# Message passing: products two and four blocks behind the sums, with four sum banks

### What is the reference?

```python
src, dst = incidence[1], incidence[0]
h = node_embedding
for _ in range(DEPTH):            # DEPTH = 3
    msgs = jnp.take(h, src, axis=0)
    msgs = relu(msgs @ W_edge + b_edge)
    agg = segment_sum(msgs, dst, num_segments=N_NODES)
    h = relu(concatenate([agg, h], axis=-1) @ W_agg + b_agg)
```

### What was edited?

The products stand further behind the sums in every engine's turn. On TensorE the edge product moves from one block behind to two, and the message product from two to four. The sums get four PSUM banks in place of two (each of the other two products keeps two), and the columns between the products get four buffers in place of two. ScalarE's and VectorE's steps are moved with them: VectorE's two steps move by one block only. Two waits become explicit (the edge product on the bank that `edge_relu` reads, `edge_relu` on the buffer that `messages` reads).

```diff
-    agg_bank, edge_bank, msg_bank = ([bank[2 * n + k][:, 0:W] for k in range(2)] for n in range(3))
+    agg_bank, edge_bank, msg_bank = ([bank[b][:, 0:W] for b in banks] for banks in ((0, 1, 2, 3), (4, 5), (6, 7)))
...
-        msg_c = [sb(f"mp_msg_cols{k}", [D, W]) for k in range(2)]
+        msg_c = [sb(f"mp_msg_cols{k}", [D, W]) for k in range(4)]
...
-            for n in range(NW - RING, NW + 5):
+            for n in range(NW - RING, NW + 8):
...
-                    for n in range(NW + 4):
+                    for n in range(NW + 6):
...
-                        if n >= 4:
-                            store_messages(n - 4)
+                        if n >= 6:
+                            store_messages(n - 6)
...
-                        reached(pe, h_ok, wins + n - 1)
+                        reached(pe, h_ok, wins + n - 3)
...
                     def edge_product(n, r, j):
                         pe.wait_ge(h_ok, wins + n + 1)
+                        reached(pe, u_ok, wins + n - 1)
...
                     def turn(do):
                         do(0, sum_edges)
-                        do(-1, edge_product)
-                        do(-2, messages)
+                        do(-2, edge_product)
+                        do(-4, messages)
                     blocks(pe, turn, MSGS)
...
                     def edge_relu(n, r, j):
                         act.wait_ge(u_mm, wins + n + 1)
-                        nc.scalar.activation(msg_c[r % 2][:, :], edge_bank[r % 2], ACT.Relu, bias=bias_edge[:, 0:1]).then_inc(u_ok, 1)
+                        reached(act, m_mm, wins + n - 3)
+                        nc.scalar.activation(msg_c[r % 4][:, :], edge_bank[r % 2], ACT.Relu, bias=bias_edge[:, 0:1]).then_inc(u_ok, 1)
...
                     def turn(do):
                         do(0, close_block)
-                        do(-1, edge_relu)
-                        do(-3, mid_part)
-                        do(-2, hi_part)
+                        do(-2, edge_relu)
+                        do(-5, mid_part)
+                        do(-4, hi_part)
                     blocks(act, turn, MSGS)
...
                     def turn(do):
                         do(0, hots)
-                        do(-5, low_part)
-                        do(-4, rest_part)
+                        do(-6, low_part)
+                        do(-5, rest_part)
                     blocks(dve, turn, MSGS)
```

More of the change, by code:

```diff
@@ L782, in more @@
                             pe.wait_ge(more_hot_ok[layer], at + 1)
-                            add_tile(r % 2, i + 1, more_hot[:, bass.ds((at & 1) * W, W)]).then_inc(tile_mm[layer], 1)
+                            add_tile(r % 4, i + 1, more_hot[:, bass.ds((at & 1) * W, W)]).then_inc(tile_mm[layer], 1)
                         first, final = edge_tiles(pe, n, r)
-                        reached(pe, h_ok, wins + n - 1)
+                        reached(pe, h_ok, wins + n - 3)
                         pe.wait_ge(edge_hot_ok, wins + n + 1)
@@ L788, in sum_edges @@
                         for c in range(ALWAYS):
-                            added = add_tile(r % 2, first + c, edge_hot[r % HOTS][:, c, :], first=c == 0)
+                            added = add_tile(r % 4, first + c, edge_hot[r % HOTS][:, c, :], first=c == 0)
                         added.then_inc(tile_mm[layer], 1)
@@ L792, in sum_edges @@
                         pe.wait_ge(h_ld[r % RING], 16 * (turns_done + j * (MSGS // RING) + r // RING + 1))
-                        nc.tensor.matmul(agg_bank[r % 2], w_agg_h[:, :], h_in[r % RING][:, :], start=False, stop=True,
+                        nc.tensor.matmul(agg_bank[r % 4], w_agg_h[:, :], h_in[r % RING][:, :], start=False, stop=True,
                                          skip_group_check=True).then_inc(win_mm, 1)
@@ L803, in messages @@
                         for c in range(2):
-                            product = nc.tensor.matmul(msg_bank[r % 2][:, c * P:(c + 1) * P], msg_c[r % 2][:, c * P:(c + 1) * P], w_agg_a[:, :],
+                            product = nc.tensor.matmul(msg_bank[r % 2][:, c * P:(c + 1) * P], msg_c[r % 4][:, c * P:(c + 1) * P], w_agg_a[:, :],
                                                        start=True, stop=True)
@@ L822, in close_block @@
                         reached(act, h_st[r % RING], 16 * (turns_done + j * (MSGS // RING) + r // RING))
-                        nc.scalar.activation(h_out[r % RING][:, :], agg_bank[r % 2], ACT.Relu, bias=bias_agg[:, 0:1]).then_inc(h_ok, 1)
+                        nc.scalar.activation(h_out[r % RING][:, :], agg_bank[r % 4], ACT.Relu, bias=bias_agg[:, 0:1]).then_inc(h_ok, 1)
                     def edge_relu(n, r, j):
                         act.wait_ge(u_mm, wins + n + 1)
-                        nc.scalar.activation(msg_c[r % 2][:, :], edge_bank[r % 2], ACT.Relu, bias=bias_edge[:, 0:1]).then_inc(u_ok, 1)
+                        reached(act, m_mm, wins + n - 3)
+                        nc.scalar.activation(msg_c[r % 4][:, :], edge_bank[r % 2], ACT.Relu, bias=bias_edge[:, 0:1]).then_inc(u_ok, 1)
                     def hi_part(n, r, j):
```

### Where does the old version spend its time?

How to read it: one execution, slowest core, us unless ns; L and a number is a source line. 1 busy time by engine, 2 the same in 40 slices (tenths; PEclk the granted TensorE clock), 3 DMA queues, 4 the chain that set the end, 5 groups by cost and what they waited for, 6 DMA issues and landing times. The chain is left out here.

```text
span 4830.5 us, 107511 instructions
## 1 busy us (share of the span) xinstructions
PE 4082.4 (85%) x21995; PEld 2647.5 (55%) x21996; DVE 3631.9 (75%) x12091; ACT 2077.7 (43%) x4610; POOL 2982.2 (62%) x2864
## 2 busy tenths in 40 slices
PE   5777769999899978999999867887778859999997
PEld 2555547777677765666666545554445524444443
DVE  8788855555455548888887678888888958888887
ACT  0333335555455542333333323223233337667676
POOL 0677767775577736444443077777777756666664
PEclk9999989999999999999999955555555579999999
DMA  0455558877687867777777533333333323334442
GB/s 6 160 172 176 174 162 240 247 234 223 200 242 239 239 189 212 237 237 243 236 236 226 183 105 108 107 106 106 108 107 108 101 85 114 119 116 119 116 117 82
DMA packets 690067, 789.19 MB, mean 163 GB/s; under 512 B 145529, under 2 KB 545648, under 8 KB 689900
## 3 DMA queue, kind: packets, MB, share of 16 engines
q1 hardware_dynamic: 577004, 568.56, 35.9%
q0 software_dynamic: 112896, 218.94, 18.1%
HBM read 414.24 MB, written 372.92 MB: 163 GB/s over the span
## 5 line engine op out<-in xcount | busy, mean ns | idle before, releaser
L759 POOL DMA_INDIRECT mp_gathered<-msg_rows,other_idx x784 | 755.0, 963 | 347.9 <-issue 205.0
L1063 POOL DMA_INDIRECT ll_gathered<-msg_rows,other_idx x392 | 375.7, 959 | 534.9 <-PE bank L1082 402.1
L525 POOL DMA_INDIRECT by_window<-so_pay,so_pos_i x392 | 388.3, 991 | 257.2 <-DVE so_pos_i L413 131.3
L775 PE MATMUL bank<-mp_edge_hot,mp_gathered 128*128 128x256 bf16 x3528 | 477.4, 276 | 66.9 <-POOLq L747 32.3
L1349 POOL DMA_INDIRECT at_kv<-kv_rows,kv_idx x392 | 432.6, 1104 | 119.3 <-issue 119.3
L1351 POOL DMA_INDIRECT at_q<-q_rows,node_idx x392 | 410.0, 1046 | 119.5 <-issue 119.5
L878 DVE TENSOR_TENSOR mp_msg_out<-mp_rest,mp_msg_out 128x256 bf16<-128x256 f32 x392 | 166.6, 425 | 384.8 <-ACT mp_msg_out L836 374.4
L1634 POOL DMA_INDIRECT ff_agg<-at_rows,last_idx x392 | 378.8, 966 | 115.8 <-issue 91.1
L823 ACT ACTIVATE mp_h_out<-bank,mp_b_agg 128x256 f32<-128x256 f32 x392 | 185.7, 474 | 564.2 <-PE bank L793 559.2
L775 PEld LDWEIGHTS bank<-mp_edge_hot,mp_gathered 128*128 x3528 | 346.8, 98 | 139.3 <-issue 95.8
L1129 PE MATMUL bank<-ll_weights,ll_x_cols 128*128 128x512 f32 x784 | 407.0, 622 | 0.0
(11 more groups left out here) (248 smaller groups left out, 9545.8 us busy)
## 6 DMA issues: line engine op xcount, KB each, us to landing
msg_rows<-mp_msg_out SPq DMA_DIRECT2D x392, 192.0 KB
mp_h_in<-h_cols SPq DMA_DIRECT2D x392, 128.0 KB
h_cols<-mp_h_out SPq DMA_DIRECT2D x392, 128.0 KB
kv_rows<-ll_proj SPq DMA_DIRECT2D x98, 512.0 KB
msg_rows<-so_msg_out SPq DMA_DIRECT2D x98, 384.0 KB
h_cols<-so_h_out SPq DMA_DIRECT2D x98, 256.0 KB
ll_h_in<-h_cols SPq DMA_DIRECT2D x196, 128.0 KB
x_rows<-ll_x_b SPq DMA_DIRECT2D x98, 256.0 KB
```

Source lines behind the costliest of these rows:

```text
L525: pool.indirect_dma_start(core.by_window, bass.IndirectOffsetOnAxis(ap=pos_i[k][:, t:t + 1], axis=0), pay[k][:, t, :], None, bounds_check= ...
L759: pool.indirect_dma_start(gathered[:, r * PARTS * D:(r + 1) * PARTS * D], None, core.msg_rows[layer % 2], bass.IndirectOffsetOnAxis(ap=cor ...
L775: product = nc.tensor.matmul(agg_bank[k], gathered[:, bass.ds(at + d * D, D)], hot, start=(first and d == 0), stop=True, skip_group_check= ...
L1063: pool.indirect_dma_start(gathered[:, r * PARTS * D:(r + 1) * PARTS * D], None, core.msg_rows[(LAYERS - 1) % 2], bass.IndirectOffsetOnAxis ...
```

### How fast was the old version?

| What | Value |
|---|---|
| median time of 3 runs | 4830.13 us (4829.11 to 4840.1) |
| time of the profiled execution | 4832.54 us |
| its span | 4830.5 us |
| TensorE busy | 4082.4 us (85%) |
| VectorE busy | 3631.9 us (75%) |
| GpSimd busy | 2982.2 us (62%) |
| ScalarE busy | 2077.7 us (43%) |

### What happened to the run time?

Slower: a run takes 3.4% more time than it did.

The changed kernel takes 4998.87 us (median of 8 runs, 4990.2 to 5001.46) against 4830.95 us before (8 runs): a ratio of 1.0341, 95% interval 1.0329 to 1.0352. It is slower by 168 us. The profiled execution took 5002.95 us, with a span of 5000.9 us.

A forecast was written before the change was run, and what follows sets the result against it. The prediction took TensorE (2.44 us a block) and GpSimd (2.50 us) to bound the layers together. It summed 4830 us before, 7 for the lost lead and 4 for emptying the pipeline to 4841 us, range 4814 to 4885.

The forecast's parts named there:

- this loss of lead: VectorE's 0/1 matrices of block m+2, no longer m+3, come after closing block m; 0 to 16 us, taken as 7.
- the right loop: Sum, ScalarE, VectorE, matrices, next sum: a loop over two blocks of 4.78 to 5.08 us, 2.39 to 2.54 a block.
- Its first term: From the end of block m's sum to the end of the matrices made after it: 2.84 us.
- Its 4 us for the longer emptying of the pipeline: At a layer's end ScalarE does some five more steps of 0.4 us, 2 us, twice: 4 us.
- the longer distances and the four banks: They remove waits that hardly exist and buy about 0 us in steady running.
- The term that was mis-sized: From the matrices to the sum's end: 1.84 us for the sum and an estimated 0.1 to 0.4 us of signalling.
- The limit named: GpSimd's gathers, at 2.50 us a block, would cap a gain anyway.

### Why was the prediction wrong?

**The main cause.** The changed kernel is 168 us slower because VectorE lost one block of lead. The messages were moved back by two blocks, VectorE's two steps by only one, so the 0/1 matrices for block m+2, which used to be ready a block earlier, are now made only after block m has been closed. Moving just these two VectorE steps one block nearer in the kernel before, and nothing else, cost 153 us (4988.65 us in one run, against 4835.19 us). Giving VectorE its lead back in the changed kernel took 111 us off (4888.17 us).

**What was right.** The prediction named this loss of lead and drew the right loop, over two blocks: end of a sum, ScalarE's turn, VectorE's parts, matrices, sum of the block after next. Its first term, 2.84 us from the end of a sum to the matrices, stands: 2.82 us in the changed kernel. Its 4 us for the longer emptying of the pipeline stand too: about 5 us were measured. It was also right that the longer distances and the four banks would gain nothing: with VectorE's lead back and the wait that the change adds on TensorE taken out, the kernel was 0.27% slower than before (4838.52 against 4825.08 us), not faster. Nearly no wait existed for them to remove.

**The term that was mis-sized.** From the matrices to the end of the sum the prediction took 1.84 us for the sum, as the trace of the kernel before has it, and an estimated 0.1 to 0.4 us of signalling, for which it named no row. It measured 2.28 us to the start of the state's product and 0.70 us for that product, 2.98 us. So the loop is 5.80 us, 2.90 us a block, and not 4.78 to 5.08. With 392 blocks each hundredth of a microsecond counts for 4 us, and the loop went from "about as long as GpSimd's 2.50 us" to well over it.

**Why the sum got longer.** 1.84 us was the sum with part of its instructions already issued. In the kernel before, matrices were ready a block ahead, TensorE's instruction stream passed its wait while the array still worked, and the nine weight loads then ran in 0.97 us without a gap. With late matrices the stream stands at the wait and has to issue the sum from there. The traces show both. The wait for the matrices sits on a register instruction in L787, here in the kernel before and then in the changed one (PEldq is TensorE's instruction stream; shortest, median and longest time in ns, first and last start in us):

```profile
L787 PEldq ALU_OP  x2: 36/36/36, 1305.6 to 1305.7; - x2
```

```profile
L787 PEldq ALU_OP  x2: 36/36/36, 1402.5 to 1402.6; - x2
```

Before, it ran at 1305.61, about 1 us ahead of that sum's first weight load (1306.64); in the changed kernel at 1402.53, 0.04 us after the matrices were done (1402.49). From 800 to 1700 us it came within 0.1 us of the end of its matrices for 226 of 276 blocks of the changed kernel, for 1 of 316 of the kernel before, and with VectorE's lead put back for 1 of 302.

From standing at the wait, the three tiles come 0.5 to 0.6 us apart, while three weight loads take 0.34 us and three matmuls 0.38 (1.15 us for nine in the kernel before). Each tile has register instructions ahead of it and among its matmuls. With fixed addresses in their place, and the same late matrices, the time from matrices to the state's product fell from 2.28 to 1.22 us and the whole kernel to 4756.63 us. That run leaves work of the stream out and sums constants, so it shows where the time goes, not a kernel to use.

The Trainium skill, "Perfetto Trace Analysis", section Sequencer Loop, says that a sequencer reads instructions in turn, pushes engine instructions into a queue and starts control instructions in its own microcode. The trace agrees as far as it shows: the gaps between tiles, 0.17 to 0.26 us, stand on "issue", and they are gone in the run with fixed addresses, where the register instructions are gone.

**A step that was left out.** The prediction gave the two added waits no term at all. On TensorE the wait is one more instruction per block. In the trace of the changed kernel two such wait instructions follow each other 0.13 us apart (1404.79 and 1404.91). Alone in the kernel before the added wait cost 40 us (4864.84 against 4825.08 us), 0.10 us a block, because TensorE is paced there by the issue of its instructions. Taking it out of the changed kernel with its lead restored brought 1.13% down to 0.27%. In the changed kernel itself it hardly adds: the loss of lead alone in the kernel before gives +153 us, the whole change +168. That fits the place of the wait, in a part of TensorE's turn that isn't in the loop; taking the wait alone out of the changed kernel was not tried.

**The limit named.** The prediction held that GpSimd's 2.50 us a block would cap any gain. It set this against TensorE's 2.44 us, but that is the step between two neighbouring blocks. Roughly every eighth step is longer. In the kernel before, from 1300 to 1350 us, two steps took 4.39 and 6.24 us, and 17 blocks take 48.07 us, 2.83 us each:

```profile
1300.32 0.70 PE L793 MATMUL bank<-mp_h_in,mp_w_agg_h 128*128 128x256 f32 x2
...
1310.25 0.70 PE L793 MATMUL bank<-mp_h_in,mp_w_agg_h 128*128 128x256 f32 x2
...
1314.64 0.69 PE L793 MATMUL bank<-mp_h_in,mp_w_agg_h 128*128 128x256 f32 x2 [0.25 <-issue]
...
1332.07 0.70 PE L793 MATMUL bank<-mp_h_in,mp_w_agg_h 128*128 128x256 f32 x2
...
1338.31 0.69 PE L793 MATMUL bank<-mp_h_in,mp_w_agg_h 128*128 128x256 f32 x2
...
1348.39 0.69 PE L793 MATMUL bank<-mp_h_in,mp_w_agg_h 128*128 128x256 f32 x2
```

So on the average TensorE was slower than GpSimd's 2.50, and GpSimd did not cap a gain: with fixed addresses and all gathers in place both layers together took 1038.3 us from the first closing to the last in place of 1111.4. TensorE was busy for 93.76 us of 100 and yet paced by the issue of its instructions, as that run and the added instruction's 0.10 us show. What makes the longer step was not looked into.

**What stays open.** With VectorE's lead back and TensorE's added wait taken out, 13 us (8 to 18 by the interval) remain. The longer emptying is part of it: from the last closing to the last `low_part` the second layer of the kernel before takes 5.0 us (1793.0 to 1798.0), the changed kernel 7.5 us (1963.0 to 1970.5) and this one 8.3 us (1801.8 to 1810.1), so some 5 to 7 us for two layers if the first empties like the second. The cause of the rest stays open. ScalarE's added wait and the four banks are among what is left, and so is the order of the two products, which that run exchanges: ScalarE waits there 125.3 us for the edge product from 800 to 1700 us, 1.5 in the kernel before, and the sums wait 18.8 us for their matrices, 9.5 before.

### What carries over to other kernels?

When steps are moved to a longer distance, count for every pair of engines how many blocks one may run ahead of the other, before and after: an engine that was moved by less than the others has lost lead, however idle it looks. When a wait becomes late, the cost isn't the wait that the profile shows (29 us here) but all that the waiting engine could have issued meanwhile; price what follows the wait from a stretch in which the engine started from standing, not from one that ran on. And where an engine shows short idle times on "issue" in every block, each instruction counts, a wait that is always met included.

### What did the runs show of the hardware?

A wait for an event two blocks back cost TensorE 0.10 us each (40 us for 392 blocks), without any waiting. A tile of three bf16 matmuls with addresses in registers took TensorE 0.5 to 0.6 us to issue from standing, against 0.38 us to run; ahead of the product behind the branch another 0.29 us stood on "issue". The Trainium skill, "Advanced Engine Details and Errata", section Control Flow Timing, gives about 108 ns for a compare-and-branch. The trace of the changed kernel differs: its 392 branches in L688, which stand ahead of that product, took TensorE 208 ns at the median (68 to 347), and VectorE's branches of the same line 56 ns (DVEq is VectorE's instruction stream).

```profile
L688 DVEq COMPARE_BRANCH  x392: 43/56/80, 678.3 to 1959.2; - x196
...
L688 PEldq COMPARE_BRANCH  x392: 68/208/347, 686.6 to 1962.0; - x196
```
